# Graph attention on one core: pairs of heads stepped in one array shape, with masks and transposes in halves of 64 rows

## The chip, the core and the metric

One NeuronCore of a Trainium2 chip runs the kernel. Its engines are TensorE (matmuls, shown as PE; its weight loads as PEld), VectorE (DVE), ScalarE (ACT), GpSimd (POOL) and SyncE (SP, which here only starts transfers). Matmul results go to PSUM, eight banks of 128 x 512 float32; VectorE and ScalarE read them there. The metric is the device time of one execution in microseconds; less is better.

## The reference

```python
xn = layernorm(x)                                   # 1250 nodes x 512
xg = layernorm(xn) * ln_g + ln_b
q, k, v = (xg @ W + b).reshape(1250, 8, 64)         # for Wq, Wk, Wv
scores = einsum('ehd,ehd->eh', q[origin], k[destination]) * 64 ** -0.5   # 41250 edges
ws = scores * edge_weights                          # a weight per edge and head
att = segment_softmax(ws, origin)
values = segment_sum(att[:, :, None] * v[destination], origin).reshape(1250, 512)
gnn = xn + (values @ W1 + b1) @ W2 + b2
mix = linear_attention(xn) @ Wp + bp                # elu + 1 feature map, 8 heads
x = x + gnn + mix
x = x + digit_shift(layernorm(x))                   # changes 32 of the 512 columns
```

## The kernel before, in words

The edges are scattered into a dense table of weights (origin x destination x head), filled with a marker where there is no edge. After the projections, the attention runs as dense attention over that table, in 30 **windows** w: three **groups** g of destination columns (512, 512, and 226 plus 110 extra columns for repeated edges, 336 in all), and in each group ten tiles of 128 origins. A window has eight heads, as four **pairs** u (two heads hh = 0, 1 of 64 rows each). A **step** d has two pairs, so a window is an even step (q = 0) and an odd step (q = 1). In this text A and B are the pairs of the even step, C and D those of the odd one.

For each pair TensorE computes scores (L1319): the two heads stand on rows 0 to 63 and 64 to 127 and write two banks. A mask (a large negative number where there is no edge) has to be added to the scores. TensorE adds it with a matmul of the identity (L1326), or ScalarE has written it into the bank ahead of the scores (lay_mask, L920; the table OVER_MASK says which). VectorE multiplies by the edge weights and keeps the running maximum (weighted, L1841), writes the negated maximum (shift_of, L1855), and ScalarE takes the exponential (exps, L912). A step later TensorE turns the result (transposes, L1342), ScalarE (probs, L927) or VectorE (odd_probs, L1862; on_act decides) copies it out of PSUM, and a step after that TensorE multiplies it by the values (values, L1364), which all go to bank 7.

In groups 1 and 2 a factor that corrects the earlier groups is spread by four transposes (factor, L1370), read by rescaled (L1887) on VectorE; in group 2 also the inverse of the denominators (inverse, L1370), read by scaled (L1901), a set of extra key rows (loser_k, L1396) and the last projection (ffn, L1388), read by added (L1906).

Seven banks are handed out in a ring: the list USES holds every use in the order of TensorE's program, use number i gets bank i % 7, and free() lets an engine wait until the use seven places earlier has been read. So the place of a use in that list decides whose reading it waits for. Letters in the list: s scores, t transposes, f factor, r inverse, l extra keys, y projection.

Each engine's program is written out by hand. TensorE's step was: scores of both pairs, their masks, the spread, projection and extra keys where due, the transposes of the step before, the values of the step before that:

```python
for d in range(ND + 4):
    w, q = d // 2, d % 2
    if d < ND:
        scores(d)
...
    if 1 <= d <= ND:
        transposes(d - 1)
    if 2 <= d <= ND:
        values(2 * d - 4)
        values(2 * d - 3)
```

Of the kernel before, what the change touches and what calls it, by code (L numbers as in the profile page):

```python
# [53 lines left out]
ODD_ON_ACT = ((2,), (1, 2), ())  # L54
OVER_MASK = (((3, 1), (1, 1), (2, 0), (2, 1)), ((3, 1), (1, 1), (2, 0), (2, 1)), ((2, 0), (2, 1), (3, 1), (0, 0), (1, 0)))
# [23 lines left out]
def laid(u, hh):  # L79

    return u > 5 and (u % 4, hh) in OVER_MASK[u // 4 // NT] and not partly_written(USE_OF["s", u, hh] - NB)


def partly_written(r):

    return USES[r][0] == "t" and rows_of(USES[r][1] // 4 % NT) < P


def lay_order(d):

    late = d // 2 >= 2 * NT
    if d % 2:
        order = ((1, 0), (0, 0), (0, 1), (1, 1))
    else:
        order = ((0, 0), (0, 1), (1, 1)) if late else ((1, 1), (0, 0), (0, 1))
    return [(2 * d + 2 + i, hh) for i, hh in order if d + 1 < ND and laid(2 * d + 2 + i, hh)]


def four(d):

    return [(2 * d + i // 2, i % 2) for i in range(4)]

# [61 lines left out]
LAID = [x for d in range(ND) for x in lay_order(d)]  # L164
LAID_OF = {x: i for i, x in enumerate(LAID)}


def gps_layer(nc, x, src, dst, w_edge, ln_g, ln_b, Wq, bq, Wk, bk, Wv, bv, W1, b1, W2, b2,
# [3 lines left out]
    with ctx:  # L172
# [240 lines left out]
        s_laid = sem("mask_laid")  # L413
# [5 lines left out]
        s_t = sem("probs_transposed")  # L419
        s_pv = sem("values_summed")  # L420
# [292 lines left out]
        def _(act):  # L713
# [201 lines left out]
            def lay_mask(u, hh):  # L915
                w = u // 4
                n = GROUPS[w // NT][1]
                act.wait_ge(s_pen, w + 1)
                free(act, ("s", u, hh))
                act.activation(use(("s", u, hh))[:, 0:n], pen[w % 2][:, 0:n], ACT.Copy).then_inc(s_laid, 1)  # L920

# [43 lines left out]
            for d in range(ND):  # L965
                w, q = d // 2, d % 2
                late = w >= 2 * NT
                if q == 0:
                    if late:
                        pairs(2 * d - 2)  # L970
# [4 lines left out]
                    if d >= 1 and not late:  # L975
                        pairs(2 * d - 2)
                    for u, hh in lay_order(d):
                        lay_mask(u, hh)
                    if d >= 1:
                        pairs(2 * d - 1)  # L980
                    exps(2 * d)
                    exps(2 * d + 1)
                else:
                    if 2 * NT <= w - 1:
                        inverse(w - 1)
                    if 2 * NT <= w + 1 < NW:
                        loser_k(w + 1)
                    pairs(2 * d - 2)
                    if not late:
                        pairs(2 * d - 1)  # L990
                    for u, hh in lay_order(d):
                        if hh == 0:
                            lay_mask(u, hh)
                    if late:
                        pairs(2 * d - 1)
                    exps(2 * d)
                    for u, hh in lay_order(d):
                        if hh == 1:
                            lay_mask(u, hh)
# [12 lines left out]
        def _(pe):  # L1012
# [287 lines left out]
            def scores(d):  # L1300
                w, q = d // 2, d % 2
                g, c = w // NT, w % NT
                d0, n = GROUPS[g]
                if g == 2 and q == 0:
                    gone(pe, ("l", w))
                for p in (2 * q, 2 * q + 1):
                    u = 4 * w + p
                    over = [laid(u, hh) for hh in range(2)]
                    bs = [use(("s", u, hh)) for hh in range(2)]
                    qs = [QT[64 * hh:64 * hh + 64, p, c * P:(c + 1) * P] for hh in range(2)]  # L1310
                    if u in (1, 2):
                        banks_left((2 * u - 2, 2 * u - 1))
                    for hh in range(2):
                        if over[hh]:
                            pe.wait_ge(s_laid, LAID_OF[u, hh] + 1)
                        else:
                            free(pe, ("s", u, hh))
                    for hh in range(2):
                        last = mm(bs[hh][:, 0:n], qs[hh], KT[64 * hh:64 * hh + 64, p, d0:d0 + n], start=not over[hh], stop=over[hh], skip_group_check=over[hh])  # L1319
                        if over[hh]:  # L1320
                            last.then_inc(s_s[2 * (p % 2) + hh], 1)
                if q == 0:
                    pe.wait_ge(s_pen, w + 1)
                for i, (u, hh) in enumerate(four(d)):
                    if not laid(u, hh):
# [742 lines left out]
```

## Time and profile before

| | |
|---|---|
| time, median of 3 runs | 711.42 us (710.21 to 711.86) |
| the profiled execution | 712.39 us, its span 710.6 us |
| TensorE busy | 685.3 us (96%) |
| VectorE, ScalarE busy | 545.7 us (77%), 397.0 us (56%) |
| the windows' part of the span | from about 316 us to the end |
| mean granted TensorE clock | 0.993 |

The windows are the second half of the span. Where one engine is busy throughout, the time is the sum of what it does; a change that shortens its work helps only as long as no other engine makes it wait.

### The profile page before, as it was taken

The numbers are of one execution on the slowest core, as the hardware profiler recorded it, in microseconds if no ns is written. First come the engines' busy times: TensorE is split into PE (matmuls) and PEld (weight loads), VectorE is DVE, ScalarE is ACT, GpSimd is POOL, SyncE is SP. The second block draws the span as 40 slices with busy tenths as digits, with TensorE's granted clock in tenths as the row PEclk, the third lists the DMA queues.
The fourth block names the chain that finished last, engine by engine and source line by source line (L and its number), as shares of the span: only waits on it lengthen the run. The fifth ranks groups of instructions, "written<-read, shape, count | busy, mean of one in ns | idle before, by whom it ended". The sixth has DMA issues, their size and how long they took to land.

```text
span 710.6 us, 13780 instructions
## 1 busy us (share of the span) xinstructions
PE 685.3 (96%) x4537; PEld 421.2 (59%) x4537; DVE 545.7 (77%) x1269; ACT 397.0 (56%) x943; POOL 399.0 (56%) x401
## 2 busy tenths in 40 slices
PE   6999999999999999999999999999999999999994
PEld 3544444854444453447777676776676776776771
DVE  3879895363424366278888898999999999999997
ACT  2443131232140121138889898898898886777671
POOL 3177777777777777777777777777720010010003
PEclk9999999999999999999999999999999999999998
DMA  9968799999784779005363544535555253353304
GB/s 279 390 223 273 279 346 337 343 357 371 240 274 139 246 245 342 4 18 227 123 238 126 193 171 151 212 123 165 195 172 190 86 194 117 116 185 116 104 2 144
DMA packets 71115, 143.12 MB, mean 201 GB/s; under 512 B 22565, under 2 KB 57137, under 8 KB 67079
## 3 DMA queue, kind: packets, MB, share of 16 engines
q1 hardware_dynamic: 48884, 120.06, 46.8%
q10 hardware_dynamic: 8464, 15.84, 6.4%
q0 software_dynamic: 13696, 6.33, 4.5%
q8 instruction: 38, 0.62, 0.3%
q14 instruction: 33, 0.27, 0.1%
HBM read 77.47 MB, written 64.80 MB: 200 GB/s over the span
## 4 chain that ended last, share of the span: by engine, by line
PE 86%; DVE 4%; issue 4%; DMA 3%; ACT 2%; DVEq 0%; ACTq 0%; POOLq 0%
PE bank L1092 18%; PE bank L1319 14%; PE bank L1077 14%; PE bank L1364 11%; PE bank L1342 10%; PE bank L1388 5%; PE bank L1326 4%; PE bank L1112 2%; DVE AR L1841 2%; DMA AR<-in_L_mix_Wq_dram 2%; PE bank L1370 2%; ACT bank L920 1%; DMA AR<-kv_rows,xd 1%; DMA V<-in_L_gnn_W_dram 1%; PE bank L1190 1%
## 5 line engine op out<-in xcount | busy, mean ns | idle before, releaser
L630 POOL DMA_INDIRECT w_tab<-pay,idx x330 | 335.5, 1017 | 124.6 <-issue 98.7
L912 ACT ACTIVATE AR<-AR,nmx 128x512 f32<-128x512 f32 (+1 forms) x180 | 118.5, 662 | 20.9 <-DVE nmx L1855 20.6
L1841 DVE CUSTOM_DVE_ANT_0 AR<-bank,AR,MX 128x512 f32<-128x512 f32 (+1 forms) x120 | 114.8, 986 | 8.2 <-PE bank L1326 7.2
L1319 PE MATMUL bank<-KT,QT 64*128 64x512 f32 (+1 forms) x480 | 109.1, 569 | 4.1 <-ACT bank L920 3.7
L1092 PE MATMUL bank<-AR 128*128 128x512 f32 (+1 forms) x240 | 106.4, 595 | 0.0
L1077 PE MATMUL bank<-AR 128*128 128x512 f32 (+1 forms) x288 | 105.7, 522 | 0.7 <-DMA AR<-in_L_mix_Wq_dram 0.7
L1364 PE MATMUL bank<-AR,V 128*64 128x128 f32 (+1 forms) x1520 | 101.9, 274 | 0.1
L927 ACT ACTIVATE AR<-bank 128x512 f32<-128x512 f32 (+3 forms) x150 | 79.8, 554 | 24.3 <-PE bank L1342 23.8
L1364 PEld LDWEIGHTS bank<-AR,V 128*64 128x64 f32 x1520 | 85.1, 137 | 10.1 <-issue 9.0
L705 POOL DMA_INDIRECT AR<-kv_rows,xd x10 | 10.5, 1052 | 134.6 <-PE bank L1364 117.2
L1342 PE MATMUL bank<-ident,AR 128*128 128x128 f32 (+4 forms) x660 | 81.1, 270 | 0.5 <-DVE MX L1841 0.5
L1077 PEld LDWEIGHTS bank<-AR 128*128 128x128 f32 x288 | 54.1, 192 | 42.9 <-issue 41.8
L1092 PEld LDWEIGHTS bank<-AR 128*128 128x128 f32 (+1 forms) x240 | 44.0, 187 | 53.0 <-issue 52.5
L1342 PEld LDWEIGHTS bank<-ident,AR 128*128 128x128 f32 (+4 forms) x660 | 72.7, 139 | 3.3 <-issue 1.7
L1841 DVE CUSTOM_DVE_ANT_0 AR<-bank,AR 128x512 f32<-128x512 f32 x60 | 63.7, 1087 | 10.9 <-PE bank L1326 10.8
L920 ACT ACTIVATE bank<-AR 128x512 f32<-128x512 bf16 (+1 forms) x122 | 63.7, 541 | 13.6 <-DVE MX L1841 11.1
L1319 PEld LDWEIGHTS bank<-KT,QT 64*128 64x128 f32 x480 | 42.1, 185 | 39.6 <-issue 19.5
L1862 DVE COPY AR<-bank 128x512 f32<-128x512 f32 (+3 forms) x70 | 42.7, 634 | 0.3 <-issue 0.3
L912 ACT ACTIVATE bias_row<-bias_row,nmx 128x512 f32<-128x512 f32 (+1 forms) x60 | 39.8, 670 | 3.6 <-DVE nmx L1855 3.6
L870 ACT ACTIVATE AR<-AR 128x512 f32<-128x512 f32 x10 | 6.3, 629 | 59.7 <-DVE AR L1677 59.7
L1841 DVE CUSTOM_DVE_ANT_0 bias_row<-bank,AR,MX 128x512 f32<-128x512 f32 (+1 forms) x40 | 38.0, 988 | 1.3 <-PE bank L1319 1.0
L1388 PE MATMUL bank<-AR 128*128 128x512 f32 x80 | 35.8, 592 | 0.0
(272 smaller groups left out, 915.6 us busy)
## 6 DMA issues: line engine op xcount, KB each, us to landing
w_tab<-ztile SPq DMA_DIRECT2D x20, 2280.0 KB, 16.4
AR<-w_tab SPq DMA_DIRECT2D x20, 2048.0 KB
AR<-w_tab SPq DMA_DIRECT2D x10, 1344.0 KB
w_tab<-ztile SPq DMA_DIRECT2D x3, 1800.0 KB
w_tab<-pay,idx POOLq DMA_INDIRECT x330
w_tab<-ztile SPq DMA_DIRECT2D x2, 1700.0 KB, 21.5
kv_rows<-AR ACTq DMA_DIRECT2D x9, 256.0 KB, 6.7
kv_rows<-V ACTq DMA_DIRECT2D x9, 256.0 KB
```

The costliest lines, as they stand in the source:

```text
L630: pool.indirect_dma_start(out=w_tab, out_offset=bass.IndirectOffsetOnAxis(ap=idx[:, k, j:j + 1], axis=0), in_=pay[:, k % RING, j, :], in_o ...
L912: act.activation(ws[g][u % 4][hh][:, 0:n], ws[g][u % 4][hh][:, 0:n], ACT.Exp, bias=nmx[:, u % 4, hh:hh + 1], accum_out=DG[g][:, c, 2 * p + ...
L920: act.activation(use(("s", u, hh))[:, 0:n], pen[w % 2][:, 0:n], ACT.Copy).then_inc(s_laid, 1)
L927: act.activation(turned(PT[g][u % 4][hh], u), turned(use(("t", u, hh)), u), ACT.Copy).then_inc(read(("t", u, hh)), 1)
L1077: last = mm(b[:, 0:n], w[:, k, m * P:(m + 1) * P], src_t(k), start=(k == 0), stop=(k == KC - 1))
L1092: last = mm(b[0:r, :], src_t(k)[:, 0:r], w[:, k, :], start=(k == 0), stop=(k == KC - 1))
L1319: last = mm(bs[hh][:, 0:n], qs[hh], KT[64 * hh:64 * hh + 64, p, d0:d0 + n], start=not over[hh], stop=over[hh], skip_group_check=over[hh])
L1342: last = mm(use(("t", u, hh))[0:rws, i * P:i * P + r], ws[g][u % 4][hh][0:r, a:a + rws], ident[0:r, 0:r], start=(i == 0), stop=(i == len(b ...
L1364: last = mm(bank[7][64 * hh:64 * hh + 64, p * P:p * P + r], v, PT[g][u % 4][hh][0:rws, i * P:i * P + r], start=(i == 0), stop=(i == len(bl ...
L1388: last = mm(use(("y", w)), (tb_last if w == NW - 1 else tb)[:, k * P:(k + 1) * P], W12[:, k, :], start=(k == 0), stop=(k == KC - 1))
L1841: v.tensor_tensor_reduce(out=ws[g][u % 4][hh][:, 0:n], in0=use(("s", u, hh))[:, 0:n], in1=Wt[w % 2][:, 0:n, h], scale=1.0, scalar=MX[g - 1 ...
L1862: v.tensor_copy(turned(PT[g][u % 4][1], u), turned(use(("t", u, 1)), u)).then_inc(read(("t", u, 1)), 1)
```

## The change

A step now goes pair by pair. Each pair's scores are followed by the first half of its mask, the first halves of an older pair's transposes (and of a spread), the second half of the mask and the second halves of the transposes. A half is a matmul over 64 of the 128 rows, so that everything but values and projection has the array shape that the scores have. The two heads of a pair are in opposite halves at any time; before a bank's second half TensorE waits for its own first half. All masks are done by TensorE, the ones laid by ScalarE and their table are gone. ScalarE copies most of the odd transposes (ODD_ON_ACT). The list of bank uses follows the new order. In VectorE's odd step shift_of(2d) and rescaled(w - 1) move ahead of the second pair.

```diff
-ODD_ON_ACT = ((2,), (1, 2), ())
-OVER_MASK = (((3, 1), (1, 1), (2, 0), (2, 1)), ((3, 1), (1, 1), (2, 0), (2, 1)), ((2, 0), (2, 1), (3, 1), (0, 0), (1, 0)))
+ODD_ON_ACT = ((0, 1, 2), (0, 1, 2, 3), (0, 1, 2))
...
     if _d < ND:
-        USES += [("s",) + x for x in four(_d)]
+        USES += [("s", 2 * _d, 0), ("s", 2 * _d, 1)]
     if _q == 0 and 2 * NT <= _w - 2 < NW - 1:
         USES += [("r", _w - 2)]
     if _q == 1 and NT <= _w - 1 < NW:
         USES += [("f", _w - 1)]
     if _d == ND + 1:
         USES += [("r", NW - 1)]
-    if _q == 1 and 2 * NT <= _w - 2 < NW:
-        USES += [("y", _w - 2)]
+    if 1 <= _d <= ND:
+        USES += [("t", 2 * _d - 2, 0), ("t", 2 * _d - 2, 1)]
+    if _d < ND:
+        USES += [("s", 2 * _d + 1, 0), ("s", 2 * _d + 1, 1)]
     if _q == 1 and 2 * NT <= _w + 1 < NW:
         USES += [("l", _w + 1)]
     if 1 <= _d <= ND:
-        USES += [("t",) + x for x in four(_d - 1)]
+        USES += [("t", 2 * _d - 1, 0), ("t", 2 * _d - 1, 1)]
+    if _q == 1 and 2 * NT <= _w - 2 < NW:
+        USES += [("y", _w - 2)]
...
+def half(j, n):
+
+    return slice(64 * j, min(64 * j + 64, n))
...
+            def mask_half(u, part):
+
+                w, n = u // 4, GROUPS[u // 4 // NT][1]
+                if part:
+                    pe.wait_ge(s_mh, mh.n)
+                else:
+                    pe.wait_ge(s_pen, w + 1)
+                for hh in range(2):
+                    rows = half((hh + part) % 2, P)
+                    last = mm(use(("s", u, hh))[:, 0:n], identb[rows, :], pen[w % 2][rows, 0:n], start=False, stop=(part == 1))
+                    if part:
+                        last.then_inc(s_s[2 * (u % 2) + hh], 1)
+                    else:
+                        mh.inc(last)
+
+            def turn_halves(u, part):
+
+                g, r = u // 4 // NT, rows_of(u // 4 % NT)
+                bl = blocks(g)
+                if part == 0:
+                    for hh in range(2):
+                        pe.wait_ge(s_exp, 2 * u + hh + 1)
+                        free(pe, ("t", u, hh))
+                for i, (a, rws, _) in enumerate(bl):
+                    for hh in range(2):
+                        rows = half((hh + part) % 2, r)
+                        last = mm(use(("t", u, hh))[0:rws, i * P + rows.start:i * P + rows.stop], ws[g][u % 4][hh][rows, a:a + rws], ident[rows, rows],
+                                  start=(part == 0 and i == 0), stop=(part == 1 and i == len(bl) - 1), is_transpose=True)
...
+            def pair_step(d, i):
+
+                u, older = 2 * d + i, 2 * d - 2 + i
+                if d < ND:
+                    scores(u)
+                    mask_half(u, 0)
+                loser = i == 1 and d % 2 == 1 and 2 * NT <= d // 2 + 1 < NW
+                if i == 0:
+                    spreads(d, 0)
+                if loser:
+                    loser_half(d // 2 + 1, 0)
+                if d >= 1:
+                    turn_halves(older, 0)
+                if d < ND:
+                    mask_half(u, 1)
+                pe.wait_ge(s_th, th.n)
+                if i == 0:
+                    spreads(d, 1)
+                if loser:
+                    loser_half(d // 2 + 1, 1)
+                if d >= 1:
+                    turn_halves(older, 1)
...
             for d in range(ND + 4):
                 w, q = d // 2, d % 2
-                if d < ND:
-                    scores(d)
+                if d <= ND:
+                    pair_step(d, 0)
+                    pair_step(d, 1)
...
@@ VectorE, odd step
                     weighted(2 * d, 0)
                     weighted(2 * d, 1)
+                    shift_of(2 * d)
+                    if NT <= w - 1:
+                        rescaled(w - 1)
                     weighted(2 * d + 1, 0)
-                    shift_of(2 * d)
                     weighted(2 * d + 1, 1)
                     if w + 1 < NW:
                         mask(w + 1)
-                    if NT <= w - 1:
-                        rescaled(w - 1)
```

TensorE's program before, the odd step of window 22 (group 2). L1319 are the four scores, banks 0 to 3; L1326 a mask, L1370 the factor, L1388 the projection, L1396 the extra keys, L1342 the first transposes. Bank 2 had held the spread inverse of the even step.

```order
L1319 MATMUL bank0<-KT,QT 128x336 [waits mask_laid]
L1319 MATMUL bank1<-KT,QT 128x336
L1319 MATMUL bank2<-KT,QT 128x336 [waits mask_laid,bank_read2]
L1319 MATMUL bank3<-KT,QT 128x336
L1326 MATMUL bank2<-AR,identb 128x336
L1370 MATMUL bank4<-ident,pay 128x128 [waits bank_read4,shift_factor_ready]
L1370 MATMUL bank4<-ident,pay 128x128 x3
L1388 MATMUL bank5<-AR 128x512 [waits bank_read5,bank_read2]
L1388 MATMUL bank5<-AR 128x512 x3
L1396 MATMUL bank6<-ident,AR 128x110 [waits bank_read6,loser_rows_loaded0]
L1396 MATMUL bank6<-ident,AR 128x110 x3
L1342 MATMUL bank0<-ident,AR 128x128 [waits bank_read0,exp_ready]
```

The same odd step in the changed kernel, with lines left out. L1282 are the scores (C in banks 0 and 1, D in 5 and 6), L1295 a half mask, L1324 half of the factor, L1350 half of the extra keys, L1312 half transposes. Bank 0 had held the spread inverse of the even step.

```order
L1282 MATMUL bank0<-KT,QT 128x336 [waits bank_read1,bank_read0]
L1282 MATMUL bank1<-KT,QT 128x336
L1295 MATMUL bank0<-AR,identb 128x336 [waits mask_ready]
L1295 MATMUL bank1<-AR,identb 128x336
L1324 MATMUL bank2<-ident,pay 128x64 [waits bank_read2,shift_factor_ready]
...
L1282 MATMUL bank5<-KT,QT 128x336 [waits bank_read6,bank_read5]
...
L1350 MATMUL bank0<-ident,AR 128x64 [waits bank_read0,loser_rows_loaded0]
...
L1312 MATMUL bank1<-ident,AR 128x64 [waits exp_ready,bank_read2,bank_read1]
L1312 MATMUL bank2<-ident,AR 128x64
```

What moved: the inverse's bank is now asked for by the first score of the odd step, not by the third, and the transposes of D's place ask for bank 1 (C's second score) and bank 2 (the factor of the same step).

VectorE's odd step of window 24 before (L1841 the weighted passes of C and D, L1855 the shift, L1728 the next window's mask, L1887 rescaled, which reads the factor):

```order
L1841 ISA bias_row1,MX2<-bank5,AR,MX1 128x336
L1841 ISA MX2 128x1
L1841 ISA bias_row2,MX2<-bank6,AR,MX1 128x336
L1841 ISA MX2 128x1
L1841 ISA AR,MX2<-bank0,AR,MX1 128x336
L1841 ISA MX2 128x1
L1855 TENSOR_SCALAR nmx<-MX2 128x2
L1841 ISA AR,MX2<-bank1,AR,MX1 128x336
L1841 ISA MX2 128x1
L1728 TENSOR_SCALAR AR<-AR 128x336
L1887 TENSOR_TENSOR AR<-bank2,QMN 128x512
```

And in the changed kernel (L1875 the weighted passes, L1889 the shift, L1921 rescaled, L1762 the mask):

```order
L1875 ISA bias_row1,MX2<-bank5,AR,MX1 128x336
L1875 ISA MX2 128x1
L1875 ISA bias_row2,MX2<-bank6,AR,MX1 128x336
L1875 ISA MX2 128x1
L1889 TENSOR_SCALAR nmx<-MX2 128x2
L1921 TENSOR_TENSOR AR<-bank0,QMN 128x512
L1875 ISA AR,MX2<-bank3,AR,MX1 128x336
L1875 ISA MX2 128x1
L1875 ISA AR,MX2<-bank4,AR,MX1 128x336
L1875 ISA MX2 128x1
L1762 TENSOR_SCALAR AR<-AR 128x336
```

What moved: the reading of the factor's bank stands between the pairs C and D, after the shift of C.

## Rows read from the trace of the kernel before

**Rows 1.** Page, parts 1 and 2: busy us, share, instructions; granted clock.

```profile
PE 685.3 (96%) x4537; PEld 421.2 (59%) x4537; DVE 545.7 (77%) x1269; ACT 397.0 (56%) x943; POOL 399.0 (56%) x401
...
PEclk9999999999999999999999999999999999999998
```

**Rows 2.** Chain that ended last, group 0: start us, us, what.

```profile
391.55 1.98 PE bank L1319 x8
393.53 0.75 PE bank L1326 x3
394.28 1.75 PE bank L1342 x16
396.03 1.90 PE bank L1364 x32
...
399.97 0.32 PE bank L1326
...
403.94 2.06 PE bank L1319 x8
```

**Rows 3.** The same chain, group 1.

```profile
467.27 1.96 PE bank L1319 x8
...
480.27 1.95 PE bank L1319 x8
```

**Rows 4.** The same chain, group 2.

```profile
594.27 1.33 PE bank L1319 x8
...
597.74 1.47 PE bank L1364 x24
599.21 1.33 PE bank L1319 x8
...
601.23 3.44 PE bank L1388 x8
...
607.82 1.33 PE bank L1319 x8
```

**Rows 5.** Timeline of TensorE, 606.4 to 607.9 us: start us, us, what.

```profile
607.44 0.27 PE L1364 MATMUL bank<-pay,AR 110*64 110x128 f32 x1
...
607.55 0.27 PE L1364 MATMUL bank<-pay,AR 110*64 110x128 f32 x1
607.75 0.55 PE L1319 MATMUL bank<-KT,QT 64*128 64x336 f32 x2
```

**Rows 6.** Timelines: weight loads of scores; short matmuls; first transpose after a switch.

```profile
403.87 0.30 PEld L1319 LDWEIGHTS bank<-KT,QT 64*128 64x128 f32 x4 [0.17 <-issue]
...
217.65 0.69 PE L1190 MATMUL bank<-AR 128*64 128x65 f32 x16
...
691.15 0.33 PE L1370 MATMUL bank<-ident,pay 128*128 128x128 f32 x1
```

**Rows 7.** Page, part 5: masks laid by ScalarE, odd copies by VectorE.

```profile
L920 ACT ACTIVATE bank<-AR 128x512 f32<-128x512 bf16 (+1 forms) x122 | 63.7, 541 | 13.6 <-DVE MX L1841 11.1
...
L1862 DVE COPY AR<-bank 128x512 f32<-128x512 f32 (+3 forms) x70 | 42.7, 634 | 0.3 <-issue 0.3
```

**Rows 8.** Timelines, group 0: a mask and VectorE's pass; a pass and the load it frees.

```profile
405.93 0.39 PE L1326 MATMUL bank<-AR,identb 128*128 128x512 bf16 x1
...
406.47 1.09 DVE L1841 CUSTOM_DVE_ANT_0 AR<-bank,AR 128x512 f32<-128x512 f32 x1 [1.21 <-PE bank L1326]
...
410.65 0.08 DVE L1841 DVE_READ_ACCUMULATOR2_ANT MX<- 128x1 f32 x1
...
410.95 0.22 PEld L1319 LDWEIGHTS bank<-KT,QT 64*128 64x128 f32 x2 [0.21 <-DVE MX L1841]
```

**Rows 9.** Timeline of group 2: weighted passes and scaled.

```profile
611.06 0.82 DVE L1841 CUSTOM_DVE_ANT_0 AR<-bank,AR,MX 128x336 f32<-128x336 f32 x1
...
611.81 0.36 DVE L1855 TENSOR_SCALAR nmx<-MX 128x2 f32<-128x2 f32 x2
612.10 0.69 DVE L1901 TENSOR_TENSOR AR<-bank,AR 128x512 f32<-128x512 f32 x1
```

More of the change, by code:

```diff
@@ L76, in on_act, with in_halves @@
     return u % 4 in ODD_ON_ACT[u // 4 // NT]
[L79 to L96, printed above, removed]
 def four(d):
     return [(2 * d + i // 2, i % 2) for i in range(4)]
+def in_halves(d):
+    return 0 <= d < ND
+def half(j, n):
+    return slice(64 * j, min(64 * j + 64, n))
 def emptied(k):
@@ L913, in exps @@
                                    accum_out=DG[g][:, c, 2 * p + hh:2 * p + hh + 1]).then_inc(s_exp, 1)
[L915 to L920, printed above, removed]
             def probs(u, hh):
@@ L966, in _ @@
                 w, q = d // 2, d % 2
[L967 to L970, printed above, removed]
+                if d == 0:
+                    exps(0)
+                    exps(1)
+                elif q == 0:
+                    pairs(2 * d - 2)
                     if NT <= w - 1:
@@ L974, in _ @@
                         keep(w - 2)
[L975 to L980, printed above, removed]
                     exps(2 * d)
+                    pairs(2 * d - 1)
                     exps(2 * d + 1)
@@ L985, in _ @@
                         inverse(w - 1)
+                    pairs(2 * d - 2)
+                    exps(2 * d)
                     if 2 * NT <= w + 1 < NW:
                         loser_k(w + 1)
[L988 to L999, printed above, removed]
+                    pairs(2 * d - 1)
                     exps(2 * d + 1)
@@ L1298, in _, with scores @@
                 general()
-            def scores(d):
-                w, q = d // 2, d % 2
+            def scores(u):
+                w, p = u // 4, u % 4
                 g, c = w // NT, w % NT
                 d0, n = GROUPS[g]
-                if g == 2 and q == 0:
+                if g == 2 and p == 0:
                     gone(pe, ("l", w))
[L1306 to L1312, printed above, removed]
+                if u in (1, 2):
+                    banks_left((2 * u - 2, 2 * u - 1))
+                for hh in range(2):
+                    free(pe, ("s", u, hh))
+                for hh in range(2):
+                    mm(use(("s", u, hh))[:, 0:n], QT[64 * hh:64 * hh + 64, p, c * P:(c + 1) * P], KT[64 * hh:64 * hh + 64, p, d0:d0 + n], start=True, stop=False)
@@ L1318, in scores @@
                     for hh in range(2):
[L1319 to L1325, printed above, removed]
-                        mm(use(("s", u, hh))[:, 0:n], identb[:, :], pen[w % 2][:, 0:n], start=False, stop=True).then_inc(s_s[i], 1)
+                        rows = half((hh + part) % 2, r)
@@ new lines, in factor_half, with inverse_half, loser_half @@
+            def factor_half(w, part):
+                if part == 0:
+                    pe.wait_ge(s_fo, w - NT + 1)
+                    free(pe, ("f", w))
+                spread_half(fo, use(("f", w)), part, s_fp)
+            def inverse_half(w, part):
+                if part == 0:
+                    pe.wait_ge(s_rb, w - 2 * NT + 1)
+                    free(pe, ("r", w))
+                spread_half(te, use(("r", w)), part, s_rp)
+            def loser_half(w, part):
+                c = w - 2 * NT
+                if part == 0:
+                    pe.wait_ge(s_kvx[c % 3], 16 * (c // 3 + 1))
+                    free(pe, ("l", w))
+                rows = half(part, X)
+                for k in range(KC):
+                    last = mm(use(("l", w))[:, k * X + rows.start:k * X + rows.stop], KVx[c % 3][rows, k * P:(k + 1) * P], ident[rows, rows],
+                              start=(part == 0 and k == 0), stop=(part == 1 and k == KC - 1), is_transpose=True)
+                if part:
+                    last.then_inc(s_kxp, 1)
+                else:
+                    th.inc(last)
```

57 lines of the change are left out of this document (24 added, 33 removed).

## The prediction

> **What bounds the kernel now.** I read the busy shares first, then the chain of work that ended last in each of the three groups of windows, then single instructions. TensorE is busy 96% of the span at full clock to the last slice [rows 1]. The chain shows that this is real work: in group 0 a step goes scores, masks, transposes, values and starts again with nothing between (391.55 to 403.94, two steps in 12.39 us [rows 2]). Group 1 takes 13.0 us a window (467.27 to 480.27 [rows 3]), group 2 takes 13.55 (594.27 to 607.82 [rows 4]), of which 3.44 is the last projection. So the kernel is bound by TensorE's own stream in the 30 windows, and VectorE comes close behind. The question is whether the new order still lets TensorE run without waiting.
>
> **What the parts of a step cost.** A change of array shape: inside one shape a value matmul starts 0.11 after the one before it on its tile and 0.16 before that one's recorded end (0.27 long); the first score matmul starts 0.07 before the recorded end of the last value matmul [rows 5]. A recorded end thus lies 0.16 behind the last column, and a switch costs 0.09, plus a load that nothing hides. That load is 0.11 for scores (four loads, two tiles side by side, in 0.30, of which 0.08 is a tail) and 0.055 for a transpose: the first after a switch lasts 0.33 where 0.27 is usual [rows 6]. The score matmuls of two heads run side by side on two halves of 64 rows: eight passes take 1.98 [rows 2], so a pair streams in 0.85 after its load, and in 0.56 with 336 columns (1.33 [rows 4]). Two more masks make 0.32 into 0.75, 0.215 each [rows 2]; 0.14 with 336 columns, in proportion. Sixteen full transposes take 1.75, 0.109 each [rows 2].
>
> **What the change adds and removes on TensorE.** A half transpose moves 64 columns, half of 0.109, behind a load of 0.055; two blocks of 64 side by side then take 0.057. The nearest row is the 16 short matmuls of 65 columns on two tiles, recorded at 0.69 less the tail of 0.16 and a load: 0.058 for two [rows 6]. A pair's eight transposes fall from 0.87 to 0.46 (0.35 with three blocks). Spreading a factor stays at 0.44, four times 0.109, since its four halves lie on one row half, 0.23 each time. All 240 masks now go through TensorE, two halves side by side, 0.43 a pair; before, 122 of them were laid by ScalarE at 0.54 [rows 7]. The first switch of three in a step goes: 0.09 and a short load.
>
> Each pair also waits twice for TensorE itself, for the first mask halves and the first transposed halves. No row shows TensorE waiting for TensorE. Its floor is the recorded tail of 0.16; on top I take 0.11, between nothing and the 0.22 of VectorE to TensorE [rows 8], so a second half starts 0.28 after the end of the first half's stream, 0.335 with an unhidden load. The bounds are 0.11 either way per pair where it binds, 120 pairs, 13 us each way; I keep them for the range.
>
> **Where the new order waits.** Three latencies: mask to VectorE, 405.93 plus 0.39 to 406.47, is 0.15 after the recorded end, 0.31 after the last column; VectorE to TensorE, 410.73 to 410.95, is 0.22; a weighted pass is recorded at 1.09 and the next starts 1.05 later [rows 8], with 336 columns 0.82 and 0.75 [rows 9]. Call the pairs of a window A, B (even step) and C, D (odd step); times count from the load of the step's first scores.
>
> Group 0. A: scores end at 0.96, first masks 1.18, first halves of the older transposes 1.41, second masks 1.47 to 1.69, second halves 1.75 to 1.98. VectorE starts A at 2.00; its first pass is recorded to 3.09. B: scores to 2.86, masks 3.08. B's transposes now want the bank that is seven uses back, which is A's first score bank of the same step: free at 3.31, so first halves run 3.37 to 3.60, second masks to 3.83, second halves 3.94 to 4.17, values 4.31 to 6.06, next step at 6.15. Before: 6.195. Twenty steps: -1 us. The saving on transposes (0.8 a step) goes into masks (0.4), into the two waits and into 0.3 of waiting for VectorE.
>
> Group 1. The odd step's spread adds one use, so D's second transpose bank is C's second score bank. C is ready at 1.87, VectorE's passes start at 2.18 and 3.23, the second is recorded to 4.32, the bank is free at 4.54; TensorE is there at 3.53. First halves 4.60 to 4.83, second masks to 5.05, second halves 5.39, values 5.54 to 7.28, end 7.37. With an even step of 6.15 a window is 13.5, against 13.0: nine windows, +4.5, and the window without a spread gives back 0.5.
>
> Group 2, windows 22 to 28. Even step: a spread comes ahead of the transposes. A is ready at 1.36, VectorE 1.67 to 3.24 for both, B's second transpose bank is free at 3.46 (TensorE was there at 2.65), first halves to 3.68, second masks to 3.83, B's passes 4.14 to 5.64, two shifts 0.3 and then scaled(), recorded at 0.69 [rows 9], to 6.63: it reads the bank of the spread, and that bank is now the one that C's first scores want. Free at 6.85; TensorE had finished its values at 5.64 and could have started at 5.73. Before, the spread's bank went to the third score bank of the odd step. Odd step, from there: C's passes 1.67 to 3.24, shift, rescaled() to 4.00; D's second transpose bank is the one that rescaled() reads, free at 4.22, and TensorE was there at 2.88. First halves 4.28 to 4.45, second masks 4.60, the loser's and the transposes' second halves to 5.19, projection 5.39 to 8.83, values 8.97 to 10.28, end 10.37. Window: 6.85 + 10.37 = 17.2 against 13.55, +3.7 for seven windows: +26. Window 29 (no loser) +3, windows 20 and 21 (no projection, no spread in the even step) +2.5 together. Group 2: +31.
>
> On the other engines the change frees time but not on the path: ScalarE lays no masks (122 at 0.54) and takes 50 of VectorE's 70 odd copies, at 0.63 [rows 7]. VectorE's order within the odd step moves rescaled() ahead of D's passes, where it would stand idle anyway. What is late next is the final table work, by the same amount.
>
> **One rule of the Trainium skill** speaks against the change: TensorEngine Tiling (Array Packing), section PSUM Bottleneck, says that tiling speeds up TensorE but not the emptying of PSUM, which may become the bottleneck. The trace agrees as far as it goes: VectorE is busy 77% of the whole span [rows 1]. By the rule the sum is the 746 below; by TensorE's stream alone it is 699.
>
> **Sum.** -1 + 4 + 31 = +34 on the profiled execution's 712.39 (span 710.6 and 1.8 around it); its median neighbours are at 711.42, 1 lower, so 745.4 to 746.4. Forecast: 746, own range 730 to 762 (13 us each way for the unseen waits, and 0.1 a step for the rest).
>
> **Rivals.** *The banks come free in time* (other side). If VectorE's reads did not gate TensorE, the waits of 0.29 per step in group 0, 1.07 in group 1's odd step, 0.86 and 1.12 and 1.40 in a window of group 2 vanish: 5.86 a step in group 0 (-7), 12.2 a window in group 1 (-8.5), 13.85 in group 2 (+2.4): -13, 699 us. For it: before, the chain of groups 0 and 2 runs through TensorE alone [rows 2, 4]. Against it: the second masks end a pair's scores, the passes on them last 1.5 to 2.1, and TensorE's next transposes stand one pair later in the same step; it decides only if those are released 0.3 (group 0) to 1.4 (group 2) sooner than worked out. Chance 0.08.
>
> *Loads bind, or the halves don't run side by side.* If each half's load takes the 0.107 that the 64-row score loads take [rows 6] and not 0.055, a half row of blocks costs 0.107: 0.4 a pair in groups 0 and 1, 0.3 in group 2, 0.4 for each of 38 spreads, some of it under the waits: about +50, 795 us. If transposes of two row halves ran one after the other, as nothing here shows them side by side, it would be some 840. Against it: the unhidden 0.055 of a transpose's load, and two tiles side by side in scores and in the short matmuls. Chance 0.08. The Trainium skill, TensorE: Matmul & The Clock Gate, section LDWEIGHTS (loading the stationary operand), has a load cost by its columns whatever its rows, by its formula an estimated 107 ns for 128. The trace's score loads agree, its transposes' loads don't; by the page the sum is 795, by the row 746.
>
> *The waits shrink to nothing net* (710 to 713): this needs group 2's three waits to be a tenth of what they are here. Chance 0.03.
>
> **How the numbers follow.** Forecast 0.81, faster rival 0.08, load rival 0.08, nothing 0.03. The likeliest gives 746. The range leaves out the first rival and the second, and reaches beyond the likeliest's own range towards both, 724 to 772. 0.2% is 1.4 us, about what a measurement of this kernel can tell from no change. Faster 0.09, same 0.03, slower 0.88.
>
> **What would show it.** In the profile after: half transposes in pairs 0.057 apart (else the load rival); steps of about 6.15 in group 0; in group 1 an odd step of 7.4 with TensorE's first half transposes of D released by VectorE's weighted pass; in group 2 windows near 17.2, with the odd step's first scores released by scaled() and D's half transposes by rescaled(). TensorE's busy share should fall below 90%. If group 2's windows come out under 14.5, my ring of banks is wrong; if group 0's steps are above 7, the halves or the self-waits are dearer than taken.

## The result and the profile after

The changed kernel takes 745.49 us (median of 8 runs, 743.43 to 748.42) against 711.79 for the kernel before: ratio 1.0476, 95% interval 1.0456 to 1.0495. Forecast were 746 and a range of 724 to 772. The profiled execution (747.27 us) has a span of 745.5 us, 34.9 more than before. Where they lie is read from the first weight load of each window's scores in both traces (before, window 0 starts at 305.6 us of the span and window 1 at 316.7; the 316 in the table on the time before is window 1):

| stretch | predicted, us | measured, us |
|---|---|---|
| window 0, with the start | 0 | +3.4 |
| windows 1 to 9 (group 0) | -1 | -1.8 |
| windows 10 to 19 (group 1) | +4 | +4.1 |
| windows 20 and 21 | +2.5 | +2.7 |
| windows 22 to 28 | +26 | +23.2 |
| window 29 and the tail | +3 | +3.3 |

The page, part 1 (busy us, share, instructions): TensorE is busy 6 us longer than in [rows 1] and stands idle 54 us instead of 25. VectorE and ScalarE have less to do.

```profile
PE 691.4 (93%) x5931; PEld 406.2 (54%) x5931; DVE 516.1 (69%) x1199; ACT 369.7 (50%) x891; POOL 399.6 (54%) x401
```

The chain that ended last, group 0 (start, us, what), beside [rows 2]. L1282 are scores, L1295 half masks, L1312 half transposes, L1413 values.

```profile
393.66 1.06 PE bank L1282 x4
394.72 0.28 PE bank L1295 x2
395.00 0.28 PE bank L1312 x8
395.50 0.31 PE bank L1312 x8
395.81 0.91 PE bank L1282 x4
396.94 0.41 PE bank L1312 x8
397.56 0.30 PE bank L1312 x8
397.87 1.90 PE bank L1413 x32
399.76 1.06 PE bank L1282 x4
...
401.04 0.24 PE bank L1312 x8
...
405.78 1.06 PE bank L1282 x4
```

Two steps take 12.12 (393.66 to 405.78) where they took 12.39. Eight half transposes, four on either row half, advance the chain by 0.24 (401.04), 0.06 for two: the two row halves do run side by side.

TensorE's timeline in the same step (start, us, what): the second halves of a mask start 0.09 after the recorded end of the first (394.61 + 0.39 to 395.09). I had taken 0.28 from the end of the stream, which is 0.12 from the recorded end.

```profile
394.61 0.39 PE L1295 MATMUL bank<-AR,identb 64*128 64x512 bf16 x2
394.83 0.45 PE L1312 MATMUL bank<-ident,bias_row 64*128 64x64 f32 x8
395.09 0.41 PE L1295 MATMUL bank<-AR,identb 64*128 64x512 bf16 x2
```

Group 1, an odd step, timelines of TensorE and of VectorE:

```profile
475.82 1.13 PE L1282 MATMUL bank<-KT,QT 64*128 64x512 f32 x4
...
480.48 0.47 PE L1312 MATMUL bank<-ident,AR 64*128 64x64 f32 x8 [0.84 <-DVE MX L1875]
...
483.29 1.13 PE L1282 MATMUL bank<-KT,QT 64*128 64x512 f32 x4
```

```profile
479.19 1.13 DVE L1875 CUSTOM_DVE_ANT_0 bias_row<-bank,AR,MX 128x512 f32<-128x512 f32 x1
```

The step takes 7.47 here (7.28 in most windows). D's half transposes stand 0.84 and start 0.16 after the recorded end of the pass that reads C's second score bank, as the forecast of the bank had it.

Group 2, a whole window, timelines of TensorE and of VectorE (L1935 is scaled(), L1921 rescaled(), L1437 the last projection):

```profile
605.83 0.83 PE L1282 MATMUL bank<-KT,QT 64*128 64x336 f32 x4
...
609.20 0.39 PE L1312 MATMUL bank<-ident,AR 64*128 64x64 f32 x6 [0.48 <-DVE MX L1875]
...
612.41 0.84 PE L1282 MATMUL bank<-KT,QT 64*128 64x336 f32 x4 [0.91 <-DVE AR L1935]
...
616.61 0.39 PE L1312 MATMUL bank<-ident,AR 64*128 64x64 f32 x6 [1.17 <-ACT bias_row L903]
...
617.62 3.70 PE L1437 MATMUL bank<-AR 128*128 128x512 f32 x8
```

```profile
611.67 0.69 DVE L1935 TENSOR_TENSOR AR<-bank,AR 128x512 f32<-128x512 f32 x1
...
615.78 0.68 DVE L1921 TENSOR_TENSOR AR<-bank,QMN 128x512 f32<-128x512 f32 x1
```

Three waits in a window of 16.89, against 13.55 in [rows 4]. The third is put down to ScalarE, but the exponentials that end there are C's, and the transposes in question are of B's probabilities, whose exponentials ended at 614.28. rescaled() ends at 616.46, 0.15 before TensorE goes on, so this is read as the bank of the factor; late_shift, below, shows it.

### The profile page after: what moved, and what is told of

It is laid out like the page before. It is cut to its first block, busy times and chain, and to the rows that moved or that the text cites. A ratio compares the mean times of both kernels' runs of the same rounds, so it can differ in the third digit from the quotient of the medians.

```text
span 745.5 us, 16324 instructions
## 1 busy us (share of the span) xinstructions
PE 691.4 (93%) x5931; PEld 406.2 (54%) x5931; DVE 516.1 (69%) x1199; ACT 369.7 (50%) x891; POOL 399.6 (54%) x401
## 4 chain that ended last, share of the span: by engine, by line
PE 78%; DVE 10%; issue 7%; DMA 3%; ACT 2%; DVEq 0%; POOLq 0%
PE bank L1063 17%; PE bank L1048 13%; PE bank L1413 11%; PE bank L1282 10%; PE bank L1312 8%; PE bank L1295 5%; PE bank L1437 5%; DVE AR L1875 3%; DVE bias_row L1875 3%; PE bank L1083 2%; DMA AR<-in_L_mix_Wq_dram 2%; DMA AR<-kv_rows,xd 1%; DVE AR L1935 1%; ACT bias_row L903 1%; DMA V<-in_L_gnn_W_dram 1%
## 5 line engine op out<-in xcount | busy, mean ns | idle before, releaser
L1875 DVE CUSTOM_DVE_ANT_0 AR<-bank,AR,MX 128x512 f32<-128x512 f32 (+1 forms) x120 | 113.7, 985 | 27.4 <-PE bank L1295 26.7
L1282 PE MATMUL bank<-KT,QT 64*128 64x512 f32 (+1 forms) x480 | 124.9, 584 | 7.3 <-DVE AR L1935 7.3
L1312 PE MATMUL bank<-ident,AR 64*128 64x64 f32 (+2 forms) x1320 | 84.6, 232 | 24.5 <-DVE MX L1875 10.2
L911 ACT ACTIVATE AR<-bank 128x512 f32<-128x512 f32 (+3 forms) x210 | 104.8, 542 | 5.0 <-PE bank L1312 5.0
L1413 PE MATMUL bank<-AR,V 128*64 128x128 f32 (+1 forms) x1520 | 101.9, 274 | 0.7 <-ACT QMN L915 0.4
L1312 PEld LDWEIGHTS bank<-ident,AR 64*128 64x128 f32 (+2 forms) x1320 | 63.6, 137 | 70.7 <-issue 26.4
L1295 PE MATMUL bank<-AR,identb 64*128 64x512 bf16 (+1 forms) x480 | 94.3, 354 | 0.9 <-DVE AR L1762 0.8
L1413 PEld LDWEIGHTS bank<-AR,V 128*64 128x64 f32 x1520 | 85.2, 137 | 10.5 <-issue 6.2
L1875 DVE CUSTOM_DVE_ANT_0 AR<-bank,AR 128x512 f32<-128x512 f32 x60 | 63.2, 1087 | 10.4 <-PE bank L1295 10.1
L1282 PEld LDWEIGHTS bank<-KT,QT 64*128 64x128 f32 x480 | 40.3, 189 | 18.9 <-issue 9.3
L1875 DVE CUSTOM_DVE_ANT_0 bias_row<-bank,AR,MX 128x512 f32<-128x512 f32 (+1 forms) x40 | 37.8, 987 | 17.7 <-PE bank L1295 15.0
L903 ACT ACTIVATE bias_row<-bias_row,nmx 128x512 f32<-128x512 f32 (+1 forms) x60 | 39.9, 666 | 18.6 <-DVE nmx L1889 18.5
L1295 PEld LDWEIGHTS bank<-AR,identb 64*128 64x128 bf16 x480 | 30.4, 96 | 31.0 <-issue 12.8
L1437 PE MATMUL bank<-AR 128*128 128x512 f32 x80 | 36.6, 602 | 0.4 <-DVE AR L1921 0.4
```

The costliest lines, as they stand in the source:

```text
L903: act.activation(ws[g][u % 4][hh][:, 0:n], ws[g][u % 4][hh][:, 0:n], ACT.Exp, bias=nmx[:, u % 4, hh:hh + 1], accum_out=DG[g][:, c, 2 * p + ...
L911: act.activation(turned(PT[g][u % 4][hh], u), turned(use(("t", u, hh)), u), ACT.Copy).then_inc(read(("t", u, hh)), 1)
L1282: mm(use(("s", u, hh))[:, 0:n], QT[64 * hh:64 * hh + 64, p, c * P:(c + 1) * P], KT[64 * hh:64 * hh + 64, p, d0:d0 + n], start=True, stop=F ...
L1295: last = mm(use(("s", u, hh))[:, 0:n], identb[rows, :], pen[w % 2][rows, 0:n], start=False, stop=(part == 1))
L1312: last = mm(use(("t", u, hh))[0:rws, i * P + rows.start:i * P + rows.stop], ws[g][u % 4][hh][rows, a:a + rws], ident[rows, rows], start=(p ...
L1413: last = mm(bank[7][64 * hh:64 * hh + 64, p * P:p * P + r], v, PT[g][u % 4][hh][0:rws, i * P:i * P + r], start=(i == 0), stop=(i == len(bl ...
```

## The experiments

All ratios are to the kernel before, run beside each of them on the same chip; differences to the changed kernel are differences of these ratios, times 711 us.

**Are the waits for banks?** *scaled_first* moves one line of VectorE:

```diff
                     weighted(2 * d, 0)
                     weighted(2 * d, 1)
+                    if 2 * NT <= w - 2:
+                        scaled(w - 2)
...
                     shift_of(2 * d + 1)
-                    if 2 * NT <= w - 2:
-                        scaled(w - 2)
```

> The changed kernel; only VectorE's scaled() is moved in its even steps, from behind the second pair's passes to behind the first pair's, where VectorE is idle 0.82 us. Theory A, banks: C's first scores wait 0.9 us in each of 8 windows of group 2 for the bank that scaled() reads, so they start 0.9 earlier; part of it comes back in the odd step, where A's halves then reach ScalarE's exponentials 0.5 too early. Gain 0.4 to 0.9 a window: -3.5 to -7, 739 to 742. Theory B: the scores wait for something else that ends at the same time (the shift behind B's second pass): no change.

746.58 us (744.62 to 751.88), ratio 1.0496 (1.0444 to 1.0548): no gain that can be measured. The trace shows why. C's scores come 0.97 sooner (even step 5.59 against 6.57), so the place is right. But A's halves in the odd step now wait for A's exponentials (0.40), and the odd step grows from 10.31 to 11.00: 0.28 a window is left. In two of the seven windows from 22 to 28 the odd step takes 12.70, since the projection is slower there: 5.40 us, and in an undisturbed window 3.70. TensorE's timeline, and the engines' busy time with TensorE's granted clock (the figure ahead of the last two) of two stretches. A clock of 1.00 is 2.4 GHz, the upper of its two levels; 0.62 is a mean over both levels, with 1.9 of the 2.5 us at the lower, 1.2 GHz:

```profile
616.93 3.70 PE L1437 MATMUL bank<-AR 128*128 128x512 f32 x8
...
633.51 5.40 PE L1437 MATMUL bank<-AR 128*128 128x512 f32 x8
```

```profile
627.50:633.50 6.00, 4.43 (x60) 3.11 (x56) 4.16 (x16) 5.28 (x17) 0.00 (x0) 1.00 0.21 70
633.50:636.00 2.50, 2.50 (x6) 1.22 (x5) 1.63 (x5) 1.24 (x3) 0.00 (x0) 0.62 0.03 7
```

*other_banks* moves no instruction, only the order of the list of bank uses:

```diff
+    _early = _q == 0 and NT <= _w < NW
+    if _early:
+        USES += [("t", 2 * _d - 2, 0), ("t", 2 * _d - 2, 1)]
     if _d < ND:
         USES += [("s", 2 * _d, 0), ("s", 2 * _d, 1)]
+    if 1 <= _d <= ND and not _early:
+        USES += [("t", 2 * _d - 2, 0), ("t", 2 * _d - 2, 1)]
     if _q == 0 and 2 * NT <= _w - 2 < NW - 1:
         USES += [("r", _w - 2)]
...
-    if 1 <= _d <= ND:
-        USES += [("t", 2 * _d - 2, 0), ("t", 2 * _d - 2, 1)]
```

> The changed kernel; no instruction moves on any engine, only the list that gives each use its bank is in another order (the spread's bank behind the older pair's, the older pair's ahead of the scores' in even steps of groups 1 and 2), so that C's first scores, B's second halves and D's second halves want banks that were read earlier. Theory A, banks gate TensorE in group 2: the waits of 0.97 (C's scores) and of some 0.3 (B's halves) in the even step go, the one of 1.17 for rescaled() shrinks to 0.7, while 0.5 to 0.7 comes back where A's halves meet ScalarE's exponentials: -1.1 to -1.5 in 8 windows and about -1 in windows 20 and 21, 732 to 736. Theory B, TensorE waits for VectorE's and ScalarE's results (scores to passes to exponentials), not for banks: 744 to 747. Each lapse of TensorE's clock adds up to 1.7.

730.23 us (729.88 to 733.44), ratio 1.0285 (1.0262 to 1.0307): 14 us less than the changed kernel, by the numbers of banks alone. A window of group 2 takes 15.49. The wait ahead of C's scores is gone, and three smaller ones are left on TensorE (L1315 are the half transposes, L906 ScalarE's exponentials, L914 its copies, L1878 VectorE's passes):

```profile
616.36 0.39 PE L1315 MATMUL bank<-ident,AR 64*128 64x64 f32 x6 [0.29 <-ACT pay L914]
620.21 0.39 PE L1315 MATMUL bank<-ident,AR 64*128 64x64 f32 x6 [0.40 <-ACT AR L906]
622.56 0.39 PE L1315 MATMUL bank<-ident,AR 64*128 64x64 f32 x6 [0.26 <-DVE MX L1878]
```

*other_banks_shift* adds an earlier shift of A in group 2's even steps:

```diff
                         odd_of(2 * d - 2)
+                    if late:
+                        shift_of(2 * d)
                     weighted(2 * d + 1, 0)
```

> other_banks, and in group 2's even steps VectorE makes the first pair's shift right behind its passes and not behind the second pair's, so ScalarE's exponentials of A start 1.6 us sooner. Theory A: the wait of A's halves for the exponentials (0.5 to 0.7 a window) goes, and half of it comes back at D's halves: -0.3 to -0.6 in 8 windows against other_banks, -2.5 to -5. Theory B (the exponentials are not waited for): as other_banks within 1.

729.1 us (728.08 to 732.88), ratio 1.0271 (1.0245 to 1.0297), which as a time is not to be told from other_banks. The trace has 15.23 a window, 0.26 less, and the wait for the exponentials is gone. The gain is below what I expected; D's halves still wait 0.27.

**Does it matter who copies, and when the shift is made?** *copies_as_before* and *late_shift* each undo a small part of the change:

```diff
-ODD_ON_ACT = ((0, 1, 2), (0, 1, 2, 3), (0, 1, 2))
+ODD_ON_ACT = ((2,), (1, 2), ())
```

> The changed kernel with the table of odd copies of before: 50 copies go back from ScalarE to VectorE (0.63 us each, 0.5 in group 2). Theory A, my prediction: VectorE has the room off the path, 745 to 747. Theory B: with banks that gate TensorE, copies that stand in VectorE's queue between passes and rescaled() or scaled() delay the release of banks: up to 1.1 us a window in group 2 and 0.3 in group 1, +8 to +14, 753 to 760.

763.41 us (762.00 to 767.16), ratio 1.0737 (1.0703 to 1.0771): 18.6 us worse than the changed kernel. It puts 70 copies back on VectorE (the tables have 30 and 100 of the 120 odd copies on ScalarE), not 50. In a window of group 2, VectorE's copies of the odd step stand behind the addition that waits for the projection (VectorE's timeline), and by the list of uses the next scores want the bank of the first of them (TensorE's). They start 0.1 after it ends; the profile names no releaser.

```profile
666.84 0.69 DVE L1940 TENSOR_TENSOR XRES<-bank,XRES 128x512 f32<-128x512 f32 x1 [2.13 <-PE bank L1437]
...
668.48 1.02 DVE L1896 COPY AR<-bank 128x384 f32<-128x384 f32 x2
```

```profile
669.14 0.83 PE L1282 MATMUL bank<-KT,QT 64*128 64x336 f32 x4 [0.86 <-issue]
```

In group 0 and group 1 an even step takes 0.4 to 0.5 longer: TensorE's first halves wait 0.32 for a bank that VectorE copies at the end of the odd step.

```diff
-                    shift_of(2 * d)
                     if NT <= w - 1:
                         rescaled(w - 1)
                     weighted(2 * d + 1, 0)
+                    shift_of(2 * d)
```

> The changed kernel; in VectorE's odd steps only the first pair's shift goes back to where it stood before, behind the second pair's first pass (one pass of 1.05 us and a wait for that pair's masks later). Theory A, my prediction: the place of this small instruction is covered, 745 to 747. Theory B: it starts ScalarE's exponentials of C, and behind these stand ScalarE's copies and the keeping of the sums; as in pairs_in_group_0, where the shift stands late, group 0's even step goes from 6.10 to 6.6, and groups 1 and 2 lose some too: +5 to +12, 751 to 758.

752.17 us (751.40 to 752.96), ratio 1.0572 (1.0548 to 1.0597): 6.8 us worse in all. Group 0's even steps go to 6.6: C's exponentials start later, everything behind them on ScalarE does too, and the sums of the last window (L915) are kept so late that TensorE's values wait (TensorE's timeline, then ScalarE's).

```profile
388.49 1.97 PE L1413 MATMUL bank<-AR,V 128*64 128x128 f32 x32 [0.35 <-ACT QMN L915]
```

```profile
387.75 0.60 ACT L915 ACTIVATE QMN<-bank 128x512 f32<-128x512 f32 x1
```

In group 2 the same run settles which engine the third wait is for. C's exponentials now start at 624.99, and TensorE goes on with D's halves at 623.37 without them. The profile names rescaled() (L1921), which no longer has the shift ahead of it, and a window takes 16.61 for 16.89:

```profile
623.37 0.39 PE L1312 MATMUL bank<-ident,AR 64*128 64x64 f32 x6 [0.91 <-DVE AR L1921]
```

**What are halves and masks worth?** *whole_transposes* makes the probabilities' transposes whole again:

```diff
-                for i, (a, rws, _) in enumerate(bl):
-                    for hh in range(2):
-                        rows = half((hh + part) % 2, r)
...
+                        for i, (a, rws, _) in enumerate(bl):
+                            last = mm(use(("t", u, hh))[0:rws, i * P:i * P + r], ws[g][u % 4][hh][0:r, a:a + rws], ident[0:r, 0:r],
+                                      start=(i == 0), stop=(i == len(bl) - 1), is_transpose=True)
```

> The changed kernel with the transposes of probabilities whole again (128 rows, 0.109 each, two changes of array shape a pair), in the place of the first halves; masks, spreads and extra keys stay halves. What do the halves save? Theory A, the prices of my prediction: a pair costs 0.41 of stream and 0.26 of switches more, less 0.1 to 0.3 of waits for first halves: +0.8 a step in group 0, about +1.1 a window in group 1, +0.7 in group 2, sum +25 to +40: 770 to 785. Theory B, the step's length is set by the banks, and TensorE's stream runs beside that: +8 or less, 746 to 754.

795.93 us (794.77 to 796.93), ratio 1.1188 (1.1170 to 1.1207). In this order halves save 50.6 us, more than the 25 to 40 that I worked out: 0.47 a pair in group 0 (14.03 a window, 12.15 with halves), and in groups 1 and 2 about 2.0 and 1.7 a window where 1.1 and 0.7 were expected. Whole transposes among half masks also bring two more changes of array shape a pair, so this is not what halves would save in the order of before.

*before_all_masks* is the kernel before with `OVER_MASK = ((), (), ())`.

> The kernel before with an empty table of masks for ScalarE: all 240 go through TensorE, 122 more, no other change. Theory A, TensorE bound: 72 at 0.215 and 50 at 0.14, +22.5 us: 734, and ScalarE's 63.7 us of laying masks give nothing back. Theory B: the masks fall in time in which TensorE waits for others, or banks come free sooner without ScalarE's early use of them: +10 or less, 720.

734.05 us (732.34 to 734.26), ratio 1.0305 (1.0288 to 1.0322): +22 where 22.5 was worked out.

**Window 0.** *mix_first* moves TensorE's projection of the last tile:

```diff
-                if d == 1:
+                if d == 0:
                     last_mix()
```

> The changed kernel; only TensorE's projection of the last tile (3.6 us) is moved, from behind step 1 to behind step 0. Window 0 is 3.7 us longer than before the change. Theory A, cover: before, this projection stood between step 1's scores and the older transposes, where TensorE would have waited for ScalarE's first exponentials; in the changed kernel that wait lies open (2.41 us) and the projection comes on top. Then the move gives back 2.4 to 2.7: 743 from 745.5. Theory B: window 0 is longer because VectorE's first passes come later with the pair order, whatever TensorE does; then no change (within 0.5).

745.06 us (743.68 to 745.29), ratio 1.0462 (1.0445 to 1.0479): not to be told from the changed kernel. In the trace window 0 falls from 14.73 to 10.94 and window 1 rises from 12.04 to 14.24: TensorE now waits 1.67 for the mask of window 1, which VectorE makes behind its passes. So the cover was lost as theory A says, but restoring it does not give the 2.4 to 2.7 that it forecast: what is won mostly goes to VectorE, which is late at the start. Part of the 14.73 is the clock. In the changed kernel's trace (busy times by stretch) TensorE stands in most of the first stretch, waiting 2.41 for the first exponentials. In the second it runs at a granted 0.70 in the mean, 3.2 of the 5.3 us at the lower level:

```profile
309.40:312.20 2.80, 0.41 (x4) 0.01 (x1) 2.33 (x6) 1.60 (x5) 1.99 (x3) 0.96 0.03 3
312.20:317.50 5.30, 5.28 (x45) 3.12 (x46) 3.48 (x8) 4.15 (x11) 4.08 (x5) 0.70 0.03 3
```

The same window takes 13.34 in the traces of scaled_first and other_banks, where this code is the same, so 1.4 of its 3.7 is the clock. Windows 0 and 1 together take 25.4 in those two traces and 25.2 in mix_first: at the same clock the move wins 0.2.

**Pairs where they pay.** Group 0 alone got shorter, so four kernels put pairs into the kernel before there and nowhere else. *pairs_in_group_0*:

```diff
+def paired(d):
+
+    return 2 <= d < 2 * NT
...
+    if paired(_d):
+        for _i in range(2):
+            USES += [(k, u, hh) for k, u in (("s", 2 * _d + _i), ("t", 2 * _d - 2 + _i)) for hh in range(2)]
+        continue
...
+                if paired(d):
+                    pair_step(d, 0)
+                    pair_step(d, 1)
+                elif d < ND:
                     scores(d)
```

> The kernel before, with steps 2 to 19 (group 0 behind its first window) in the changed kernel's manner: pairs, half masks, half transposes, odd copies of three pairs by ScalarE, no masks by ScalarE there; steps 0, 1 and 20 on as before. Theory A, each group on its own: a window of group 0 takes 12.13 to 12.25 in the changed kernel against 12.39, and nine of them give -1.3 to -2.3, with nothing lost elsewhere: 709 to 710.5 against 711.8. Theory B, the seams cost what is won (the first window of pairs waits for VectorE, the first step of group 1 for banks): 711.5 to 714.

715.91 us (715.09 to 719.19), ratio 1.0075 (1.0055 to 1.0095): 0.75% slower. Even steps take 6.61, and TensorE's values wait for the sums that ScalarE copies out of bank 7; VectorE's odd step still had the shift in its old place. This pointed to late_shift, and to *pairs_with_early_shift*, which also lets ScalarE keep those sums ahead of its copies (not in the lines shown):

```diff
-    return 2 <= d < 2 * NT
+    return 2 <= d < 2 * NT + 2
...
                     weighted(2 * d, 1)
+                    if paired(d) or d == 1:
+                        shift_of(2 * d)
```

> pairs_in_group_0 with VectorE's first shift of the odd step directly behind its pair's passes, with ScalarE's keeping of the sums ahead of its copies, and with pairs up to step 21. Theory A: even steps of group 0 fall from 6.61 to 6.05, so a window takes 12.05 against 12.39 of before: -0.35 in eight windows, -0.5 in window 10, +1 for the two seams: 708.5 to 710 against 711. Theory B: the seams take it all: 711 to 713.

711.47 us (709.70 to 713.96), ratio 1.0009 (0.9994 to 1.0024). Even steps are 6.11; which of the two moves did it these runs don't part, but in late_shift the shift alone makes the difference. The seam behind the pairs, where one manner of step gives way to the other, takes a window of 14.39 for 13.41. *pairs_soft_seam* leaves out ScalarE's masks in the step behind it:

```diff
-    return u > 5 and not paired(u // 2) and (u % 4, hh)
+    return u > 5 and not paired(u // 2) and not paired(u // 2 - 1) and (u % 4, hh)
```

> pairs_with_early_shift, and the first step behind the pairs has all its masks by TensorE, so that ScalarE does not have to lay some in the step that turns over. Theory A, the seam's 1.2 us come from masks that ScalarE lays late: -0.5 to -1 against pairs_with_early_shift. Theory B, they come from banks that the four scores want at once: 0 to +0.6 (two or three masks more on TensorE at 0.215).

710.03 us (708.84 to 713.15), ratio 0.9987 (0.9972 to 1.0003); that window is 13.22. *pairs_from_window_2* begins later:

```diff
-    return 2 <= d < 2 * NT + 2
+    return 4 <= d < 2 * NT + 2
```

> pairs_soft_seam with windows 0 and 1 wholly in the manner of before, so that pairs begin at step 4. In pairs_soft_seam windows 1 and 2 take 0.4 longer than before and windows 3 to 8, 10 and 11 together 2.6 less. Theory A: the seam costs nothing once VectorE is ahead of TensorE: -0.4 against pairs_soft_seam, 709 to 709.7 against 711.6, the lower bound of the gain 0.1%. Theory B: the seam moves with its cost (0.3 to 0.5): as pairs_soft_seam, 709.8 to 711.

708.30 us (707.00 to 709.85), ratio 0.9952 (0.9933 to 0.9970): 3.4 us faster than the kernel before, by an interval that lies wholly below 1. Windows 2 to 8 take 12.03 to 12.15, and the others stay within 0.1 of before but for the two around the seam, which are 0.8 shorter together. The page, part 1, has TensorE busy for a larger share than in [rows 1]:

```profile
PE 683.1 (97%) x4932; PEld 413.7 (59%) x4932; DVE 537.7 (76%) x1252; ACT 385.2 (55%) x925; POOL 397.8 (56%) x401
```

## Why the prediction was right, and where not

*The steps that held.* Half transposes side by side: 0.06 for two, 0.057 taken. The rival of dear loads or of halves one after the other is out. Group 0's step: 6.06, 6.15 predicted. Group 1's: 7.28 and 6.11 in most windows, 7.37 and 6.15. Group 2's: 6.57 and 10.31, 6.85 and 10.37. other_banks shows that the numbers of the banks cost 14 us of the result, with every instruction in its place, and late_shift that D's halves wait for rescaled().

*A rule that was borne out, and a price that was not.* The Trainium skill, TensorEngine Tiling (Array Packing), section PSUM Bottleneck, has it that tiles speed up TensorE and not the emptying of PSUM. The runs agree: halves are worth 50 us in this order (whole_transposes), and what TensorE then waits for are banks that VectorE and ScalarE have yet to read. By the Trainium skill, TensorE: Matmul & The Clock Gate, section LDWEIGHTS (loading the stationary operand), an estimated 0.107 for every load of 128 columns would have given 795. These half transposes, at 0.06 for two, disagree, and the measured time decides.

*Sizes that were off.* The profile's waits (0.48, 0.91 and 1.17 in a window of group 2, 0.84 in group 1) can't be set beside the forecast's as they stand: the profile counts from the recorded end of the work before, the forecast from the end of its stream, which it put 0.16 earlier, and for C's scores from a change of shape (0.09) behind that. In the forecast's terms the waits are 0.64, 0.98 and 1.33 for 0.86, 1.12 and 1.40, and 1.00 for 1.07. TensorE came within 0.15 of the times worked out; the releases in group 2's even step came 0.16 (B's bank) and 0.27 (scaled()) sooner, so that step takes 6.57 for 6.85.

*A sign that missed.* TensorE's busy share was to fall below 90%; it is 93%. In windows 22 to 28 alone it is 85% (100.2 of 118.1 us; before, TensorE was busy there throughout). The first 305 us, which the change leaves alone, hold up the share of the whole span.

*A step that failed: the covered work of VectorE and ScalarE.* I took the copies handed to ScalarE (70 of 90, not the 50 of 70 that I read from one group of the page) for time freed off the path, and gave the shift's earlier place no price at all. Undone, each by itself, they cost 18.6 and 6.8 us: with banks and exponentials gating TensorE, an instruction of VectorE is on the path through what stands behind it. The sum didn't suffer, since it was made with them in their new places. A reader who had dropped either as unimportant would have been wrong by that much.

*A term that was missing: window 0.* The projection of the last tile had covered the wait for the first exponentials (before, it ran from 311.41 to 315.01 while ScalarE made them). It now comes behind that wait: +2.3 at full clock and +3.7 in the profiled run, where the sum has nothing. The term of windows 22 to 28 was 3 too high, so the sum came out. That the median lies within 1 us of the forecast is luck; the terms of the windows held to about 3.

*The rival "banks come free in time"* was worked out too simply for group 2. With the banks changed a window takes 15.49, not 13.85: exponentials, copies and passes gate TensorE next (0.40, 0.29, 0.26). Counted from the end of the stream, 0.16 more each, these three make 1.4 of the last 1.6; the rest I have not separated.

*Where the 34 us come from*, as far as the runs part it: +22 for masks that ScalarE had laid (measured in the kernel before), -50 for halves (measured in the changed kernel), +14 for the order of the banks. The rest, about +48, is by difference, and no run shows it part by part: pairs that wait for VectorE and ScalarE within a step, TensorE's waits for itself, and the two changes of shape a pair that whole transposes would need in this order. At the 0.26 a pair expected for these, an estimate, 31 us stand in both the 48 and the 50.

## What to carry to other kernels

When an order of work is cut into smaller pieces, write down for each buffer of a ring who read it last and when that engine gets there: the ring's length in uses, not in steps, decides what waits. Where the new order pays in one stage only, use it there alone, and look at each seam. Before calling an instruction covered, name what stands behind it on its engine.

## What the runs showed of the hardware

TensorE's granted clock has two levels in these traces, 1.00 (2.4 GHz) and 0.50 (1.2 GHz), and fell to the lower one around waits in a busy stream. In the changed kernel it fell after TensorE had stood for 2.2 us, near the end of the wait for the first exponentials: 0.70 in the mean of the next 5.3 us, after 2.8 us with 0.41 of work. The same wait in scaled_first and other_banks was not followed by a fall. In scaled_first the clock fell 0.6 and 0.3 us into a projection, in two windows of seven that look alike up to there; the last waits before it were 1.17 and 1.10, and 1.17 to 1.18 in the other five. Such a fall made the projection 1.7 us longer (5.40 for 3.70).

The times of the runs go with their mean clock: 743.43 us at 0.996, 748.42 at 0.989, and 0.007 of 745 us is 5.2. One more execution on record, outside the eight, took 751.78 at 0.987. The eight runs of the changed kernel spread over 5.0 us, the eight of the kernel before over 2.3. What decides whether a wait brings a fall of the clock these runs don't settle.
